# One encoder layer on one core: ffn2 as Strassen's seven products, ffn1 two steps ahead

## The chip, the cores and the metric

One core of one Trainium2 chip. The metric is the device time of one execution in microseconds, the median of several.

## The reference

8192 tokens (512 x 4 x 4) of 512 features go through one encoder layer. Attention mixes, for every token, its own 8 heads after a softmax over products that this kernel reduces to sums per head; what follows is plain:

```python
attn_out = out.reshape(S, H, Wd, NH * depth) @ Wfc.T
o1 = _ln(x + attn_out, g1, be1)
ffn = jax.nn.relu(o1 @ W1.T + b1) @ W2.T + b2      # 512 -> 2048 -> 512
return _ln(o1 + ffn, g2, be2)
```

## The kernel before

Tokens are handled in 16 blocks (NB) of 512 (TB), each as 4 token tiles of 128. dff = 2048 is cut into 16 chunks (NJ) of 128. To keep float32 accuracy at 16-bit speed each operand of ffn1 and ffn2 is split into a high and a low float16 part, scaled by powers of two, and three products (high x high, low x high, high x low) are added in PSUM.

A step is one dff chunk j of one block b. ffn1 (L989) makes the hidden chunk for the 512 tokens: 4 feature chunks x 3 products = 12 matmuls of 512 columns into hps. ScalarE (hidden, L372) writes the high part hhi and the float32 value hf from it, VectorE (hidden_low, L659) writes hlo = hf - hhi. ffn2 (L1002) adds the chunk to 4 accumulators of 128 tokens x 512 features: 12 matmuls of 512 columns. ffn1 runs one step ahead of ffn2. At the end of a block add_ffn (L688) adds the accumulators to the residual o1b into y2; stats and ln2 (L678) normalise y2 in the next block, and SyncE stores it. The last block does its last 6 chunks by token tile (L1119, L875).

The attention and first layer norm of block b+1 ("front") are woven by hand into the steps of block b, as `if j == ...` lines in the block_steps of each engine: VectorE L817, ScalarE L466, TensorE L1134. Their order is: exp_scores, e_parts, weighted_x (TensorE), xbar_out, project_q (TensorE), head_rows, project_out (TensorE), add_attention, stats, layer_norm1, o1_high and o1_low, residual. Two DMA transposes (turn, L241) bring the result into oT for ffn1; turn_x does the same for x, for the scores. SyncE issues all of them in the order of L272 to L279. Every engine works off its own queue in order; semaphores join them. POOL (L287) computes 1/std (inv_std) and the maximum over partitions (token_max).

In block 0 the weights are still being split: W1 and W2 arrive in quarters, high_w1 and high_w2 on ScalarE (L416, L421) and low_w1 and low_w2 on VectorE (L715, L722) turn one quarter at a time (2048 columns) into float16 parts. W1 is staged in the memory of w2, so low_w1 must be through with a quarter before w2 is written there.

## Time and profile before

| | before |
|---|---|
| median of 3 runs | 1436.15 us (1434.34 to 1438.81) |
| the profiled execution: time | 1435.99 us |
| the profiled execution: span | 1434.2 us |
| TensorE clock granted, mean share of 2.4 GHz | 0.993 |

The span is what the trace covers; the 1.8 us beside it lie around it. All times in the trace are counted from the span's start. A matmul's row gives its latency; as matmuls are pipelined, its cost in a stream is the distance to the next one's start. The chain's view gives those distances directly.

### The profile page before, as it was taken

How to read it: one execution, taken by the hardware profiler on the slowest of the kernel's cores; microseconds unless marked ns; L12 is line 12 of the kernel's file. 1: busy time of each engine (PE TensorE's matmuls, PEld its weight loads, DVE VectorE, ACT ScalarE, POOL GpSimd, SP SyncE). 2: the span in 40 equal slices, each digit the busy share in tenths (PEclk: the TensorE clock that was granted, in tenths of full speed). 3: DMA queues.
4: the chain of work that ended last, by engine and by line, in shares of the span. 5: the costliest groups of instructions: out<-in, count | busy, mean ns of one | idle time of the engine just before them, and what ended most of it. 6: DMA issues, size and time to landing. Idle time of an engine off the chain costs nothing.

```text
span 1434.2 us, 20585 instructions
## 1 busy us (share of the span) xinstructions
PE 1413.9 (99%) x8039; PEld 677.3 (47%) x8039; DVE 736.7 (51%) x1506; ACT 523.6 (37%) x790; POOL 56.7 (4%) x93
## 2 busy tenths in 40 slices
PE   7999999999999999999999999999999999999998
PEld 6544444444444444444444444444444444444443
DVE  6766463554545455453564545555454464534524
ACT  6653432334233343332333333333332434322322
POOL 0100000000000000000000000000000000000001
PEclk8999999999999999999999999999999999999999
DMA  9312030321303121021311303122021311200100
GB/s 354 109 30 62 31 82 10 91 31 51 70 1 92 30 84 38 30 70 22 92 30 45 77 1 92 30 61 60 27 66 30 91 30 45 45 0 30 30 30 30
DMA packets 135046, 80.02 MB, mean 56 GB/s; under 512 B 122400, under 2 KB 124192, under 8 KB 130976
## 3 DMA queue, kind: packets, MB, share of 16 engines
q1 hardware_dynamic: 134512, 78.39, 20.8%
q8 instruction: 63, 1.03, 0.3%
q14 instruction: 39, 0.32, 0.1%
q10 hardware_dynamic: 432, 0.27, 0.1%
HBM read 31.47 MB, written 16.78 MB: 34 GB/s over the span
## 4 chain that ended last, share of the span: by engine, by line
PE 96%; SPq 1%; DMA 1%; DVE 1%; POOL 0%; ACT 0%; issue 0%; POOLq 0%; DVEq 0%
PE hps L997 46%; PE acc L1021 15%; PE acc L1022 15%; PE acc L1026 15%; DMA oT<-in_w2T 1%; PE aux L970 1%; PE aux L922 1%; PE aux L960 1%; PE aux L942 1%; SPq L222 1%; PE aux L1067 0%; PE acc L1113 0%; SPq L209 0%; POOL var_eps L328 0%; PE aux L927 0%; DVE y L892 0%
## 5 line engine op out<-in xcount | busy, mean ns | idle before, releaser
L997 PE MATMUL hps<-oT,w1hi 128*128 128x512 f16 x2040 | 606.7, 379 | 0.0
L378 ACT ACTIVATE hhi<-hps,b1S,cc 128x512 f16<-128x512 f32 x250 | 194.3, 777 | 800.3 <-PE hps L997 800.2
L664 DVE TENSOR_TENSOR hlo<-hf,hhi 128x512 f16<-128x512 f32 x250 | 173.1, 692 | 568.7 <-ACT hf L382 568.6
L997 PE MATMUL hps<-oT,w1lo 128*128 128x512 f16 x1020 | 386.6, 379 | 0.0
L1021 PE MATMUL acc<-w,hhi 128*128 128x512 f16 x996 | 377.3, 379 | 0.9 <-ACT hhi L378 0.9
L1022 PE MATMUL acc<-w,hhi 128*128 128x512 f16 x996 | 377.4, 379 | 0.0
L997 PEld LDWEIGHTS hps<-oT,w1hi 128*128 128x128 f16 x2040 | 199.6, 98 | 240.7
L1026 PE MATMUL acc<-w,hlo 128*128 128x512 f16 x996 | 255.6, 379 | 0.0
L382 ACT ACTIVATE hf<-hps,b1S,cc 128x512 f32<-128x512 f32 x250 | 192.3, 769 | 0.0
L997 PEld LDWEIGHTS hps<-oT,w1lo 128*128 128x128 f16 x1020 | 99.8, 98 | 120.4
L1026 PEld LDWEIGHTS acc<-w,hlo 128*128 128x128 f16 x996 | 97.5, 98 | 117.5
L1021 PEld LDWEIGHTS acc<-w,hhi 128*128 128x128 f16 x996 | 97.2, 98 | 115.9 <-issue 3.9
L1022 PEld LDWEIGHTS acc<-w,hhi 128*128 128x128 f16 x996 | 97.3, 98 | 115.1 <-issue 4.6
L694 DVE SCALAR_TENSOR_TENSOR y<-acc,cc,o1b 128x512 f32<-128x512 f32 x60 | 40.9, 744 | 45.1 <-PE acc L1026 45.1
L309 POOL TENSOR_SCALAR var_eps<-mv 128x4 f32<-128x4 f32 x31 | 9.0, 291 | 1079.0 <-DVE mv L635 752.2
L362 ACT ACTIVATE xp<-xb,xsc 128x512 f16<-128x512 f32 x64 | 40.9, 710 | 23.6 <-DVE xsc L549 23.6
L555 DVE SCALAR_TENSOR_TENSOR xp<-xb,xsc,xp 128x512 f16<-128x512 f32 x64 | 43.9, 746 | 0.0
L651 DVE SCALAR_TENSOR_TENSOR yz<-yz,rstd,be1B 128x512 f32<-128x512 f32 x64 | 43.7, 746 | 0.0
L644 DVE SCALAR_TENSOR_TENSOR yz<-yz,mv,g1B 128x512 f32<-128x512 f32 x64 | 43.7, 746 | 0.0
L685 DVE SCALAR_TENSOR_TENSOR y<-y,rstd,be2B 128x512 f32<-128x512 f32 x60 | 42.3, 746 | 0.0
L681 DVE SCALAR_TENSOR_TENSOR y<-y,mv,g2B 128x512 f32<-128x512 f32 x60 | 42.3, 746 | 0.0
L356 ACT ACTIVATE xp<-xb 128x512 bf16<-128x512 f32 x64 | 39.3, 622 | 2.7 <-DMA xb<-in_x 2.7
(174 smaller groups left out, 732.7 us busy)
## 6 DMA issues: line engine op xcount, KB each, us to landing
xb<-in_x SPq DMA_DIRECT2D x16, 1024.0 KB, 5.1
...
```

The lines of the kernel that those rows point to most:

```text
L378: act.activation(hhi[:, s], hps[s][:, :], ACT.Relu, bias=b1S[:, j:j + 1], scale=c1).then_inc(hhi_ready, 1)
L382: act.activation(hf[:, s], hps[s][:, :], ACT.Relu, bias=b1S[:, j:j + 1], scale=c1).then_inc(hf_ready, 1)
L555: dve.scalar_tensor_tensor(xp[:, 1, t], xb[:, slot, t], xsc[:, t:t + 1], xp[:, 0, t], ALU.mult, ALU.subtract).then_inc(xlo_ready, 1)
L644: dve.scalar_tensor_tensor(yz[:, t], yz[:, t], mv[:, 0, t, 0:1], g1B[:, :], ALU.subtract, ALU.mult).then_inc(zg_ready, 1)
L651: dve.scalar_tensor_tensor(yz[:, t], yz[:, t], rstd[:, 0, t:t + 1], be1B[:, :], ALU.mult, ALU.add).then_inc(z_ready, 1)
L664: dve.tensor_tensor(hlo[:, s], hf[:, s], hhi[:, s], ALU.subtract).then_inc(hlo_ready, 1)
L681: dve.scalar_tensor_tensor(y2[:, t], y2[:, t], mv[:, 1, t, 0:1], g2B[:, :], ALU.subtract, ALU.mult).then_inc(z2g_ready, 1)
L685: dve.scalar_tensor_tensor(y2[:, t], y2[:, t], rstd[:, 1, t:t + 1], be2B[:, :], ALU.mult, ALU.add).then_inc(out_ready, 1)
L997: mm = te.matmul(hps[s][:, :].rearrange("p (t k) -> p t k", t=NT), w[:, c, cols_], oT[:, slot, o, :, c], start=(k == 0), stop=(k == 3 * NC ...
L1021: te.matmul(acc[t][:, :], hhi[:, s, tok], w2[:, j // 4, 0, j % 4], start=(j == 0), stop=False)
L1022: te.matmul(acc[t][:, :], hhi[:, s, tok], w2[:, j // 4, 1, j % 4], start=False, stop=False)
L1026: mm = te.matmul(acc[t][:, :], hlo[:, s, tok], w2[:, j // 4, 0, j % 4], start=False, stop=(j == NJ - 1))
```

## The change

ffn2 is computed by Strassen's scheme. A step now covers 256 tokens (two tiles) and two dff chunks: half h of a block, pair k of 8. The hidden values of a step are a 2 x 2 arrangement of 128 x 128 tiles (token tile by dff chunk), the weights are 2 x 2 (dff chunk by half of the 512 output columns). Seven products of sums of these take the place of eight. So hidden now keeps nine tiles in hf, filled by two Relus of 256 columns and three additions on VectorE (hidden_combine); hidden_high and hidden_low make the high and low parts of seven of them (896 columns). The seven products of 256 columns accumulate in macc over 8 steps; drain (six operations on VectorE, twice per block) adds them with their signs straight into the residual o1b, where ln2 also works, so that y2 is gone. w2 now holds seven weight tiles per pair: two are copies and five are combinations, which combine_w2 on POOL makes in block 0, ahead of high_w2 and low_w2 for each pair. ffn1 makes the same columns as before in 24 matmuls of 256 and runs two steps ahead. The front's steps are moved up by one to five steps in all blocks but block 0; the two layer norm steps stand apart; SyncE's store goes behind the transposes, and the residual waits for its landing; the last block's by-tile ending is gone; ScalarE's and VectorE's loops are unrolled.

The diff, cut to its core (eight columns of indentation left out):

```diff
-hhi = sb("hhi", [P, 2, TB], f16)
-hlo = sb("hlo", [P, 2, TB], f16)
-scr = sb("scr", [P, 2, D])
+hf = sb("hf", [P, 2, 9, P])
+hhi = sb("hhi", [P, 2, NM, P], f16)
+hlo = sb("hlo", [P, 2, NM, P], f16)
+wfcF_sb = sb("wfcF", [P, D])
...
+def w2_combined(k):
+    src, o = (w2_f32, 12800) if k % 2 == 0 else (w2_f32, 9216) if k < 5 else (gz_f32, 0)
+    return src[:, o:o + 5 * HD].rearrange("p (m n) -> p m n", m=5)
...
-        store(b - 1)
+        if b + 3 < NB:
+            next_x(b + 3, (b + 3) % 2)
         if b + 2 < NB:
             turn_x(b + 2, b % 2)
-        if b + 3 < NB:
-            next_x(b + 3, (b + 3) % 2)
         if b + 1 < NB:
             turn(b + 1, (b + 1) % 2)
+        store(b - 1)
...
+    def combine_w2(k):
+        pool.wait_ge(dma_w2[k // 2], 16)
+        if k >= 2:
+            pool.wait_ge(w2lo_ready, 2 * (k - 1))
+        st, wc = w2_pair(k), w2_combined(k)
+        whole = st.rearrange("p (c a n) -> p c a n", c=2, a=2)
+        pool.tensor_tensor(wc[:, 0:2], whole[:, :, 0], whole[:, :, 1], ALU.add).then_inc(w2_combined_ready, 1)
+        pool.tensor_tensor(wc[:, 2], w2_part(k, 0, 1), w2_part(k, 1, 1), ALU.subtract).then_inc(w2_combined_ready, 1)
+        pool.tensor_tensor(wc[:, 3], w2_part(k, 1, 0), w2_part(k, 0, 0), ALU.subtract).then_inc(w2_combined_ready, 1)
+        pool.tensor_tensor(wc[:, 4], w2_part(k, 0, 0), w2_part(k, 1, 1), ALU.add).then_inc(w2_combined_ready, 1)
     inv_std(0, mv_ready, 0)
+    combine_w2(0)
+    combine_w2(1)
     token_max(1)
+    for k in range(2, NK):
+        combine_w2(k)
     inv_std(0, mv_ready, 1)
     token_max(2)
...
+    def hidden(g):
+        s, k = g % 2, g % NK
         act.wait_ge(ffn1_done, g + 1)
+        if g >= 2:
+            act.wait_ge(hlo_ready, g - 1)
+        act.activation(hf[:, s, 0:2].rearrange("p m k -> p (m k)"), hps[s][:, 0:2 * P], ACT.Relu,
+                       bias=b1S[:, 2 * k:2 * k + 1], scale=c1).then_inc(hf_ready, 1)
+        act.activation(hf[:, s, 2:9:6], hps[s][:, 2 * P:4 * P].rearrange("p (m k) -> p m k", m=2), ACT.Relu,
+                       bias=b1S[:, 2 * k + 1:2 * k + 2], scale=c1).then_inc(hf_ready, 1)
+    def hidden_high(g):
+        s = g % 2
+        act.wait_ge(h_combined, 3 * (g + 1))
+        if g >= 2:
             act.wait_ge(ffn2_done, g - 1)
...
+    def high_w2(k):
+        act.wait_ge(w1lo_ready, k // 2 + 1)
+        if k == 0:
+            act.wait_ge(w2_squares, 2)
+        act.activation(w2[:, k, 0, 0:2], w2_pair(k).rearrange("p (m n) -> p m n", m=4)[:, 0:4:3], ACT.Copy,
                        scale=sc[:, 3:4]).then_inc(w2hi_ready, 1)
+        act.wait_ge(w2_combined_ready, 4 * (k + 1))
+        if k == NK - 1:
+            act.wait_ge(w2lo_ready, 2 * k)
+        act.activation(w2[:, k, 0, 2:NM], w2_combined(k), ACT.Copy, scale=sc[:, 3:4]).then_inc(w2hi_ready, 1)
...
     squares_w2(3)
+    high_w1(1)
+    act.wait_ge(hidden_scale, 2)
+    act.wait_ge(w2_squares, 2)
+    hidden(0)
     act.wait_ge(w2_scale, 1)
     high_w2(0)
+    hidden(1)
+    hidden_high(0)
+    high_w2(1)
+    hidden_high(1)
     def block_steps(b, slot, front, ahead):
...
+            g = NJ * b + j + 2
+            if g < NJ * NB:
+                hidden(g)
+            if first and j + 2 < NK:
+                high_w2(j + 2)
+            if first and j in (0, 2):
+                high_w1(2 + j // 2)
+            if front:
+                if first and j == 0:
+                    x_squares(1, 1)
+                if first and j == 2:
                     x_high(1, 1)
...
+    def hidden_combine(g):
+        s = g % 2
+        dve.wait_ge(hf_ready, 2 * (g + 1))
+        dve.tensor_tensor(hf[:, s, 3:5], hf[:, s, 0:2], hf[:, s, 2:9:6], ALU.add).then_inc(h_combined, 1)
+        dve.tensor_tensor(hf[:, s, 5:7], hf[:, s, 0:9:8], hf[:, s, 1:3], ALU.subtract).then_inc(h_combined, 1)
+        dve.tensor_tensor(hf[:, s, 7], hf[:, s, 1], hf[:, s, 2], ALU.add).then_inc(h_combined, 1)
+    def hidden_low(g):
+        s = g % 2
+        dve.wait_ge(h_combined, 3 * (g + 1))
         dve.wait_ge(hhi_ready, g + 1)
+        if g >= 2:
             dve.wait_ge(ffn2_done, g - 1)
...
+    def drain(b, half_):
+        h = 2 * b + half_
+        o = o1b[:, b % 2, 2 * half_:2 * half_ + 2].rearrange("p t f -> p (t f)").rearrange("p (q n) -> p q n", n=HD)
+        m = macc[:, :].rearrange("p (q n) -> p q n", n=HD)
+        dve.wait_ge(o1b_ready, b + 1)
+        dve.wait_ge(macc_done, 2 * h + 1)
+        dve.scalar_tensor_tensor(o[:, 2:4], m[:, 0:2], c2, o[:, 2:4], ALU.mult, ALU.add).then_inc(drained, 1)
+        dve.scalar_tensor_tensor(o[:, 0:2], m[:, 2:4], c2, o[:, 0:2], ALU.mult, ALU.add).then_inc(drained, 1)
+        dve.wait_ge(drained, ND * h + 2)
+        dve.scalar_tensor_tensor(o[:, 1:3], m[:, 1:3], c2, o[:, 1:3], ALU.mult, ALU.add).then_inc(drained, 1)
+        dve.wait_ge(macc_done, 2 * h + 2)
+        dve.scalar_tensor_tensor(o[:, 0:4:3], m[:, 4:6], c2, o[:, 0:4:3], ALU.mult, ALU.add).then_inc(drained, 1)
+        dve.wait_ge(drained, ND * h + 3)
+        dve.scalar_tensor_tensor(o[:, 1:3], m[:, 4:6], minus_c2, o[:, 1:3], ALU.mult, ALU.add).then_inc(drained, 1)
+        dve.wait_ge(ffn2_done, NK * (h + 1))
+        dve.wait_ge(drained, ND * h + 5)
+        dve.scalar_tensor_tensor(o[:, 1:3], macc[:, 6 * HD:7 * HD].unsqueeze(1).broadcast_to([P, 2, HD]), c2,
+                                 o[:, 1:3], ALU.mult, ALU.add).then_inc(drained, 1)
...
+    def low_w2(k):
+        dve.wait_ge(w1lo_ready, k // 2 + 1)
+        dve.wait_ge(w2hi_ready, 2 * k + 1)
+        dve.scalar_tensor_tensor(w2[:, k, 1, 0:2], w2_pair(k).rearrange("p (m n) -> p m n", m=4)[:, 0:4:3], sc[:, 3:4],
+                                 w2[:, k, 0, 0:2], ALU.mult, ALU.subtract).then_inc(w2lo_ready, 1)
+        dve.wait_ge(w2hi_ready, 2 * k + 2)
+        dve.scalar_tensor_tensor(w2[:, k, 1, 2:NM], w2_combined(k), sc[:, 3:4],
+                                 w2[:, k, 0, 2:NM], ALU.mult, ALU.subtract).then_inc(w2lo_ready, 1)
...
+    dve.wait_ge(hidden_scale, 3)
+    dve.tensor_scalar(minus_c2, c2, -1.0, None, ALU.mult).then_inc(hidden_scale, 1)
+    low_w1(1)
     dve.wait_ge(r1_done, 1)
     scores_max(1, aux[1][:, 400:400 + NT * NH].rearrange("p (t h) -> p t h", t=NT))
+    hidden_combine(0)
     low_w2(0)
+    hidden_combine(1)
+    hidden_low(0)
     dve.tensor_copy(wrp[:, :, 0], wr_c[:, :, :]).then_inc(wrp_split, 1)
...
+            g = NJ * b + j
+            if first and j + 1 < NK:
+                low_w2(j + 1)
+            if g + 2 < NJ * NB:
+                hidden_combine(g + 2)
+            if g + 1 < NJ * NB:
+                hidden_low(g + 1)
+            if first and j in (0, 2):
+                low_w1(2 + j // 2)
+            if first and j == 0:
                 dve.wait_ge(dma_rows, 16 * 3)
             if first and j == 1:
                 x_scale(1)
+            if first and j == 3:
+                x_low(1, 1, range(NT))
+            if first and j == 6:
+                residual(0, 0)
+            if not first and j == 0:
+                out_stats(b - 1, range(NT))
+            if front:
+                if at(0, 2):
+                    scores_shift(n, mxB[:, :])
+                if at(1, 3):
+                    e_parts(n)
+                if at(2, 4):
+                    xbar_out(n)
+                if at(3, 5):
+                    head_rows(n)
+                if at(4, 8):
+                    add_attention(n, nslot)
+                if ahead and at(4, 6):
+                    x_scale(b + 2)
+                if at(5, 9):
+                    stats(n, 0, yz, y_ready, bn_ready, mv_ready)
+                if ahead and at(6, 8):
+                    x_low(b + 2, slot, range(NT))
+            if j == 7:
+                drain(b, 0)
+            if front:
+                if at(8, 10):
+                    layer_norm1_centre(n)
+                if at(9, 11):
+                    layer_norm1_scale(n)
+                if at(10, 12):
+                    o1_low(n)
+            if not front and j == 9:
+                out_stats(b, range(0, 2))
+            if not first and j == (11 if front else 3):
+                ln2(b - 1, (0, 1), b)
+            if not first and j == (12 if front else 4):
+                ln2(b - 1, (2, 3), b)
+            if not front and j == 13:
+                ln2(b, (0, 1), NB)
+            if ahead and j == 13:
                 scores_sum(b + 2)
                 scores_max(b + 2, None)
+            if front and j == 14:
                 residual(n, nslot)
...
+    def ffn1(g):
+        j, slot = g % NJ, g // NJ % 2
+        half_, pair = j // NK, j % NK
+        hidden_ = hps[g % 2][:, :].rearrange("p (q t k) -> p q t k", q=2, t=2)
+        if g >= 2:
+            te.wait_ge(hf_ready, 2 * (g - 1))
+        if g > 0 and g < NK and g % 2 == 0:
+            te.wait_ge(w1lo_ready, g // 2 + 1)
+        for q in range(2):
+            cols_ = slice((2 * pair + q) * P, (2 * pair + q + 1) * P)
+            k = 0
             for c in range(NC):
+                for w, o in ((w1hi, 0), (w1hi, 1), (w1lo, 0)):
+                    mm = te.matmul(hidden_[:, q], w[:, c, cols_], oT[:, slot, o, 2 * half_:2 * half_ + 2, c],
+                                   start=(k == 0), stop=(k == 3 * NC - 1))
                     k += 1
         mm.then_inc(ffn1_done, 1)
...
+    PRODUCTS = ((5, 3), (0, 4), (1, 5), (4, 2), (2, 0), (3, 1), (6, 6))
+    def ffn2(g):
+        s, h, pair = g % 2, g // NK, g % NK
         te.wait_ge(hhi_ready, g + 1)
         te.wait_ge(hlo_ready, g + 1)
...
         for j in range(NJ):
+            g = NJ * b + j
+            if g + 2 < NJ * NB:
+                if j == NJ - 2:
+                    te.wait_ge(dma_oT, 32 * n)
+                ffn1(g + 2)
+            if front and at(2, 4):
                 weighted_x(n, nslot)
+            if front and at(3, 5):
                 project_q(n, nslot)
+            if front and at(4, 6):
                 project_out(n)
+            if front and n + 1 < NB and at(9, 11):
                 scores(n + 1, slot)
+            ffn2(g)
+    te.wait_ge(bound_ready, 4)
+    ffn1(1)
+    for b in range(NB):
...
```

## Rows read from the trace of the kernel before

**Rows 1.** The page: busy time by engine, and the chain by engine
```profile
PE 1413.9 (99%) x8039; PEld 677.3 (47%) x8039; DVE 736.7 (51%) x1506; ACT 523.6 (37%) x790; POOL 56.7 (4%) x93
PE 96%; SPq 1%; DMA 1%; DVE 1%; POOL 0%; ACT 0%; issue 0%; POOLq 0%; DVEq 0%
```

**Rows 2.** Chain in order of time: start us, length us, what
```profile
567.36 5.18 PE hps L997 x24
575.13 2.59 PE hps L997 x12
653.80 5.18 PE hps L997 x24
```

**Rows 3.** Stretches: busy us and instructions of each engine in one middle block
```profile
653.80:740.25 86.45, 86.45 (x496) 40.66 (x494) 44.12 (x91) 30.50 (x47) 3.07 (x5) 1.00 0.20 51
```

**Rows 4.** Instructions in order of time, TensorE, early: start us, us, engine, line
```profile
34.59 1.09 PE L1059 MATMUL hps<-oT 128*128 128x128 bf16 x16 [1.54 <-DMA oT<-in_w2T]
35.52 5.12 PE L1067 MATMUL aux<-wr_c,xb 128*128 128x8 f32 x32
```

**Rows 5.** Instructions in order of time, TensorE, a step with weighted_x
```profile
598.27 0.95 PE L922 MATMUL aux<-ep,xp 128*128 128x24 bf16 x32
599.08 0.35 PE L927 MATMUL aux<-ep,masks_b 128*128 128x24 bf16 x8
```

**Rows 6.** Groups of instructions, VectorE: busy us, mean ns of one, idle before
```profile
L664 DVE TENSOR_TENSOR hlo<-hf,hhi 128x512 f16<-128x512 f32 x250 | 173.1, 692 | 568.7 <-ACT hf L382 568.6
L694 DVE SCALAR_TENSOR_TENSOR y<-acc,cc,o1b 128x512 f32<-128x512 f32 x60 | 40.9, 744 | 45.1 <-PE acc L1026 45.1
L675 DVE TENSOR_TENSOR o1b<-yz,b2B 128x2048 f32<-128x2048 f32 x16 | 36.6, 2285 | 0.0
```

**Rows 7.** Instructions in order of time, VectorE, the same middle block
```profile
574.05 0.69 DVE L664 TENSOR_TENSOR hlo<-hf,hhi 128x512 f16<-128x512 f32 x1 [1.90 <-ACT hf L382]
574.66 2.46 DVE L631 BATCH_NORM_STATS2 bn<-y 128x6 f32<-128x512 f32 x4
590.20 0.18 DVE L562 TENSOR_TENSOR e<-ee,xisc 128x32 f32<-128x32 f32 x1
591.19 0.19 DVE L576 TENSOR_TENSOR ep<-e,ep 128x32 bf16<-128x32 f32 x1
612.83 2.73 DVE L555 SCALAR_TENSOR_TENSOR xp<-xb,xsc,xp 128x512 f16<-128x512 f32 x4
```

**Rows 8.** Instructions in order of time, ScalarE, the same step
```profile
598.48 0.78 ACT L378 ACTIVATE hhi<-hps,b1S,cc 128x512 f16<-128x512 f32 x1 [3.73 <-PE hps L997]
599.15 0.77 ACT L382 ACTIVATE hf<-hps,b1S,cc 128x512 f32<-128x512 f32 x1
```

**Rows 9.** Groups of instructions, ScalarE: copies from PSUM of 256 and 512 columns
```profile
L442 ACT ACTIVATE scr<-hps 128x256 f32<-128x256 f32 x2 | 0.7, 380 | 1.8 <-PE hps L1051 1.8
L446 ACT ACTIVATE wfcS<-acc 128x512 f32<-128x512 f32 x1 | 0.6, 598 | 0.0
```

**Rows 10.** DMA issues: kind, count, KB where given, us to landing
```profile
oT<-gzb SPq DMA_TRANSPOSE x30, 4.5
```

**Rows 11.** Instructions in order of time, VectorE, scores of block 1
```profile
49.35 0.21 DVE L523 TENSOR_REDUCE rmx<-rp 128x8 f32<-128x32 f32 x1
```

**Rows 12.** Instructions in order of time, POOL: the all-reduce and its follower
```profile
55.35 2.52 POOL L303 PARTITION_ALL_REDUCE mxB<-rmx  x1 [17.25 <-issue]
65.26 0.25 POOL L316 TENSOR_SCALAR spare<-half 128x4 f32<-128x4 f32 x1 [7.39 <-issue]
```

**Rows 13.** Groups of instructions, POOL: its tensor_tensor of four columns
```profile
L311 POOL TENSOR_TENSOR rstd<-var_eps,half 128x4 f32<-128x4 f32 x31 | 33.0, 1063 | 2.6
```

**Rows 14.** Instructions in order of time, TensorE: ffn1 of block 1 begins
```profile
134.96 0.59 PE L997 MATMUL hps<-oT,w1hi 128*128 128x512 f16 x2
```

**Rows 15.** Instructions in order of time, the end: TensorE's and VectorE's last
```profile
1427.08 0.38 PE L1130 MATMUL acc<-w,xb 128*128 128x512 f16 x1
1430.96 0.75 DVE L892 SCALAR_TENSOR_TENSOR y<-y,rstd,be2B 128x512 f32<-128x512 f32 x1 [0.77 <-POOL rstd L330]
```

More of the change, by code:

```diff
@@ L481, in block_steps @@
-                    if ahead and j == 5:
-                        x_squares(b + 2, slot)
-                    if ahead and j == 6:
-                        x_high(b + 2, slot)
-                    if first:
-                        if j == 0:
-                            high_w1(1)
-                        if j == 1:
-                            high_w2(1)
-                        if j in (4, 6):
-                            high_w1(j // 2)
-                        if j in (5, 7):
-                            high_w2((j - 1) // 2)
@@ new lines, in block_steps @@
+                    if first and j + 2 < NK:
[6 more added lines that the diff above has]
+                        if first and j == 2:
+                            x_high(1, 1)
+                        if j == (3 if first else 1):
+                            exp_scores(b + 1)
+                        if ahead and j == (5 if first else 3):
+                            x_squares(b + 2, slot)
+                        if ahead and j == (7 if first else 5):
+                            x_high(b + 2, slot)
+                        if j == (12 if first else 10):
+                            o1_high(b + 1)
@@ new lines, in out_stats, with ln2 @@
+            def out_stats(b, ts):
+                dve.wait_ge(drained, ND * (2 * b + ts[-1] // 2 + 1))
+                for t in ts:
+                    dve.bn_stats(bn[:, 1, t], o1b[:, b % 2, t]).then_inc(bn2_ready, 1)
+                for t in ts:
+                    dve.wait_ge(bn2_ready, NT * b + t + 1)
+                    dve.sem_inc(dve_passed, 1)
+                    dve.bn_aggr(mv[:, 1, t], bn[:, 1, t]).then_inc(mv2_ready, 1)
+            def ln2(b, ts, stds):
+                dve.wait_ge(rstd_ready[1], stds)
+                for t in ts:
+                    o = o1b[:, b % 2, t]
+                    dve.scalar_tensor_tensor(o, o, mv[:, 1, t, 0:1], g2B[:, :],
@@ L852, in block_steps @@
                         x_scale(1)
-                    if ahead and j == 6:
-                        x_scale(b + 2)
-                    if ahead and j == 7:
-                        x_low(b + 2, slot, range(NT))
-                    if j == 2:
-                        scores_shift(n, mxB[:, :])
-                    if j == 3:
-                        e_parts(n)
-                        if first:
-                            x_low(1, 1, range(NT))
-                    if j == 10:
-                        stats(n, 0, yz, y_ready, bn_ready, mv_ready)
@@ L905, in _ @@
+            out_stats(NB - 1, (2, 3))
+            ln2(NB - 1, (2,), NB + 1)
+            ln2(NB - 1, (3,), NB + 2)
         @block.tensor
@@ L981, in ffn1_first @@
                         te.wait_ge(w1lo_ready, 1)
+                    for q in range(2):
+                        for c in range(NC):
+                            for w, o in (((w1hi, 0), (w1hi, 1)), ((w1lo, 0),))[part]:
+                                mm = te.matmul(hidden_[:, q], w[:, c, q * P:(q + 1) * P], oT[:, 0, o, 0:2, c],
+                                               start=(part == 0 and q == 0 and c == 0 and o == 0),
+                                               stop=(part == 1 and q == 1 and c == NC - 1))
@@ L1154, in block_steps @@
-                    if front or j < NJ - NTAIL:
-                        ffn2(NJ * b + j, j, b)
-                    elif j == NJ - 1:
-                        ffn2_by_token_tile(b)
-                    if front and j == NJ - 1:
-                        te.wait_ge(dma_oT, 32 * n)
-                        ffn1(NJ * n, 0, nslot)
-            block_steps(0, 0, True)
-            for b in range(1, NB - 1):
-                block_steps(b, b % 2, True)
-            block_steps(NB - 1, 1, False)
+                    ffn2(g)
```

334 lines of the change are left out of this document (86 added, 248 removed).

## Prediction

> **What bounds the kernel now.** I read the page's busy shares and chain first: TensorE is busy 99% of the span and carries 96% of the chain [rows 1]. The change is worth what it does to TensorE's queue, plus any wait that it opens there. Next the chain in order of time [rows 2]: twelve matmuls of 512 columns take 2.59 us, 216 ns each, and from block to block (567.36 to 653.80) 86.44 us pass. A step (one dff chunk) is 24 such matmuls, 5.18 us; 16 steps make 82.9 us, and the next block's attention matmuls the other 3.57 us. Nothing is left for a gap. VectorE is busy 44.1 us and ScalarE 30.5 us of a block [rows 3]; both have room.
>
> **TensorE's columns.** A new step (256 tokens, two dff chunks) has 24 ffn1 and 21 ffn2 matmuls of 256 columns: 45 x 256 columns for 24 x 512, 6% fewer. No row has a 16-bit matmul of 256 columns. Neighbours: sixteen of 128 columns, each with a weight load, take the 0.93 us from 34.59 to 35.52, 58 ns each [rows 4], and 512 columns take 216; the line between gives 111 ns at 256, half of the long one 108. I take 110, near the line, as a fixed part per matmul shows in both. Loads of 128 columns don't set the pace: 32 matmuls with a load each pass in the 0.81 us from 598.27 to 599.08, 25 ns each [rows 5]. Step: 45 x 0.110 = 4.95 us, 0.23 less, -59 us over 256 steps (-82 at 108 ns, -47 at 111).
>
> The Trainium skill (TensorE: Matmul & The Clock Gate, Back-to-back issue gap) gives N/2.4 + 2.5 ns, 109.2 ns at 256 columns; an estimate by it would be 9 us below my sum.
>
> **VectorE's step.** f32 tensor_tensor takes 692 ns at 512 columns and 2285 at 2048 [rows 6]: 1.04 ns a column and 0.16 us. A queued one starts early: 574.05 to 574.66 is 0.61 us for an operation of 0.69, and four scalar_tensor_tensor take 2.73, 0.66 apart for 0.744 [rows 6, 7]. hidden_combine (256, 256, 128 columns) is then 0.34 + 0.34 + 0.21, hidden_low (896 columns) 1.01: 1.90 us a step where hlo took 0.61. A drain is six operations of 512 columns from PSUM, 4.2 us with its three waits on itself, two per block, for four adds (2.7 us). VectorE's block: 44.1 + 16 x 1.29 + 8.4 - 2.7 = 70.4 us, of 84. On average it fits; what counts is where its queue lies in TensorE's way.
>
> In a step that TensorE starts at T, ffn1 is in at T+2.64, ScalarE begins 0.21 us later (598.27 to 598.48) [rows 5, 8], and two Relus of 256 columns take 0.46 + 0.55 us (0.67 apart and 0.77 long at 512; a copy falls from 598 to 380 ns when halved) [rows 8, 9]. So hidden_combine starts at T+3.86 and hidden_low ends near T+5.8; TensorE wants it at T+7.6, in the next step. 1.8 us of cover, and 4.95 - 1.90 = 3.05 us per step for other work. Stats (2.46 and the aggregates, 2.8), x_low, centre, scale, ln2 (2.7 each), residual (2.3) and o1_low (2.4) [rows 6, 7] all fit singly. x_squares, x_high and o1_high now stand ahead of hidden_high on ScalarE, but hidden_low wants that copy only a step later, so they cost nothing. The store is queued behind the transposes on SyncE; residual, which now waits for its landing, stands two steps after ln2, some 5 us more than the store needs. The transposes land 4.5 us after issue [rows 10], four steps before ffn1 reads them: nothing.
>
> **The junctions.** The seven products fill the accumulators, so ffn2's first step of a half waits for drain. Drain starts at T+5.77, its third operation ends at T+7.96; TensorE is there at T+7.59. Its fifth and sixth end at T+9.3 and T+10.1, for products 5 and 7 at 9.3 and 10.0. The last wait sums all: 0.55 us per junction. Queued behind the drain are combine, low and, at a block's start, out_stats and scores_shift: e_parts then ends at T+7.4 of step 1, and weighted_x wants it at T+7.6: just covered, 0. 30 junctions after block 0: +16.5 us.
>
> **Block 0.** POOL now builds five of the seven w2 combinations per pair. Before, rmx was written at 49.35 and the all-reduce stood at 55.35; its follower, which waits for nothing, began at 65.26 [rows 11, 12]. I read this as 5.8 us ahead of the all-reduce, 2.5 in it and 7.4 behind it. With low_w1(1) now ahead of scores_max, rmx comes at 52.0 and combine_w2(2) starts near 67.6. A combine (1280 columns in four operations) has no row: from below VectorE's rate, 4 x 0.16 + 1.3 = 2.0 us [rows 6]; from above 1.06 us more per operation, POOL's own time for 4 columns [rows 13], 6.2 us. I take 3.7, nearer to VectorE's row, the only one of such a length.
>
> The Trainium skill (GPSIMD Engine Reference, Elementwise) has 4497 ns for 2048 columns, an estimate of 2.8 us; it would end block 0 some 1 to 2 us sooner.
>
> High_w2(2), with high_w1(2) and x_squares behind it on ScalarE's queue, waits for that: w2(2) 71.3 to 72.6, high_w1(2) to 74.6, low_w1(2) on VectorE to 76.9. TensorE, out of work at 64.3, waits for w1lo: 12.6 us. From there VectorE is the slower one: per step it has 1.90, low_w2's 512 and 1280 columns (2.2 us at 1.04 ns a column) and in turn low_w1 2.3, x_low 2.7 with e_parts 1.2 (590.20 to 591.38) [rows 7], xbar_out 1.8, residual 2.3 with x_scale. Step by step: iterations 1 to 7 begin at 76.9, 81.8, 89.3, 97.3, 103.2, 108.1, 116.2; weighted_x waits for 97.3; o1_low ends at 147.5, the transposes let ffn1(16) start at 152.0 and block 0 ends at 162, with ffn1(16) and (17) done. Without these two (5.3 us) that is 156.7, against 134.96 before [rows 14]: +21.7 us, the gain of its own steps included.
>
> **Tail.** The last matmul goes in at 1427.08 and the last store's data stands at 1431.7, 2.5 us before the end [rows 15]: 6.9 us from TensorE's end. Now drain runs 3.5 us past it, then out_stats, POOL and two normalised tiles: 12.1 us. +5.2.
>
> **Sum**, on the profiled execution (span 1434.2, time 1435.99, at the median 1436.15): +21.7 - 240 x 0.23 (55.2) + 16.5 + 5.2 = -11.8: span 1422.4, time 1424.
>
> **Rivals.**
> 1. VectorE's operations don't overlap: each costs its full length, a step 2.23 us and drain 4.5. Drain then starts 0.33 us later and lasts 0.3 longer: +0.52 per junction (+16 us), e_parts ends past T+8.4 and weighted_x waits 0.85 us in 13 blocks (+11), block 0 +5: 1456, slower. It decides from 2.1 us per VectorE step. Against it: the starts in [rows 7]. 17%. The Trainium skill (VectorE: DVE Perf Modes, The DRAIN you can't avoid) says that the next operation starts only when the pipe has emptied; the trace's 0.61 us for a 0.69 us operation does not agree.
> 2. A 256-column matmul costs 120 ns, as each needs its load hidden in half the time: the step is 5.40 us and the change does not do what it says: 1424 + 256 x 0.45 = 1539. From 115 ns on there is no gain. Against it: 25 ns per load [rows 5]. 5%.
> 3. POOL's 7.4 us are not charged to combine_w2: block 0 loses 7 us less: 1417. 15%.
> 4. The drain's start is earlier or its reads shorter, and junctions are free: 1408. 13%.
> 5. Forecast as summed: 50%, own range 1415 to 1435.
>
> **How the numbers follow.** Low end: 108 ns (-20) alone or free junctions give 1404 to 1408. High end: rival 1 in part, POOL at its upper bound (+4): 1448. 0.3% (4.3 us) is what a measurement of this kernel can tell from no change: faster is below 1431.8. Of the forecast's 50%, 40 lie below that and 10 within 0.3%; of rivals 3 and 4, 25 and 3; rivals 1 and 2 are slower. Faster 0.65, same 0.13, slower 0.22.
>
> **What the profile would show.** Right: twelve matmuls of 256 columns in 1.32 us; VectorE busy 83 to 86% of a middle block, its combine-to-low stretch 1.9 us; blocks of 83.9 us (16 x 4.95 + 3.57 + 1.1); waits of ffn2's first matmuls of a half for drain, under 1 us each; one TensorE wait of some 12 us near 64 us for w1lo, with POOL idle before it. Wrong: waits of weighted_x or ffn2 for hlo in middle blocks (rival 1), a matmul pace above 0.115 (rival 2), or waits for dma_oT, which I cost at nothing after block 0.

## The result, and the profile after

| | before | after |
|---|---|---|
| median | 1436.68 us (10 runs, 1434.34 to 1440.87) | 1431.45 us (10 runs, 1428.54 to 1434.19) |
| profiled execution: time, span | 1435.99, 1434.2 us | 1430.76, 1428.9 us |
| TensorE clock granted, mean share | 0.993 | 0.985 |

The ratio is 0.9959, with an interval of 0.9945 to 0.9973: 0.4% faster. The prediction was 1424, a gain of 12.1 us; 5.2 came.

The page of the kernel after, busy time by engine and the chain by engine, answers to [rows 1]:

```profile
PE 1361.9 (95%) x13415; PEld 1198.2 (84%) x13415; DVE 1164.0 (81%) x2415; ACT 656.4 (46%) x1058; POOL 85.1 (6%) x122
PE 81%; DVE 12%; issue 2%; DMA 2%; SPq 1%; ACT 1%; POOL 1%; DVEq 0%; POOLq 0%; ACTq 0%
```

TensorE is busy for 52 us less, and the span is only 5.3 us shorter: 47 us went into waits, mostly for VectorE, which now carries 12% of the chain. The middle blocks come first: the chain's pace (start, length, what) and one block's stretch (busy us of PE, PEld, DVE, ACT, POOL; clock; DMA), which answer to [rows 2, 3].

```profile
616.85 2.62 PE hps L1049 x24
...
621.76 2.62 PE hps L1049 x24
```
```profile
676.54:760.08 83.54, 82.73 (x830) 72.86 (x829) 69.50 (x148) 38.30 (x63) 3.02 (x5) 1.00 0.25 53
```

A matmul of 256 columns costs 2.62 / 24 = 109.2 ns and a step 4.91 us; the block takes 83.54 us: 16 x 4.91, the 3.57 of the attention matmuls, and 1.4 more, 0.70 for each of two junctions (the places where a half ends). The chain there:

```profile
630.50 0.12 PE macc L1070
...
630.73 0.42 DVE hf L684
631.14 0.20 DVE hf L685
631.35 1.00 DVE hlo L693
632.35 0.66 DVE o1b L715
...
633.71 0.76 DVE o1b L718
...
634.60 0.27 PE macc L1068
```

Ahead of drain (L715 to L725) VectorE's queue holds two combines (L684, L685) and hidden_low (L693), so that TensorE's first ffn2 matmul of the next half (L1068) waits.

Block 0 is where the forecast and the trace part. POOL, in order of time (all-reduce, then the first and last operation of combine_w2(2), and two operations of the later ones):

```profile
58.78 0.55 POOL L311 PARTITION_ALL_REDUCE mxB<-rmx  x1 [12.27 <-issue]
66.50 1.25 POOL L337 TENSOR_TENSOR w<-gzb 128x512 f32<-128x512 f32 x1 [7.17 <-issue]
...
69.09 0.71 POOL L340 TENSOR_TENSOR w<-gzb 128x256 f32<-128x256 f32 x1
...
77.74 2.87 POOL L337 TENSOR_TENSOR w<-o1b 128x512 f32<-128x512 f32 x1 [4.67 <-DVE w L780]
...
87.83 1.57 POOL L340 TENSOR_TENSOR gzb<-o1b 128x256 f32<-128x256 f32 x1
```

VectorE in order of time, the same stretch:

```profile
73.12 2.35 DVE L771 SCALAR_TENSOR_TENSOR w1lo<-w,sc,w1hi 128x2048 f16<-128x2048 f32 x1 [10.71 <-ACT w1hi L440]
...
77.85 0.42 DVE L684 TENSOR_TENSOR hf<-hf 128x256 f32<-128x256 f32 x1
...
79.39 1.25 DVE L561 TENSOR_SCALAR xsq<-xsq 128x4 f32<-128x4 f32 x1
...
85.06 1.48 DVE L684 TENSOR_TENSOR hf<-hf 128x256 f32<-128x256 f32 x1
...
87.20 1.61 DVE L693 TENSOR_TENSOR hlo<-hf,hhi 128x896 f16<-128x896 f32 x1
88.74 2.81 DVE L771 SCALAR_TENSOR_TENSOR w1lo<-w,sc,w1hi 128x2048 f16<-128x2048 f32 x1
```

L684 takes 0.42 us at 77.85, where POOL's operation of 77.74 is the one that stands still, and 1.48 at 85.06, beside a POOL that works; low_w1 takes 2.35 us alone and 2.81 beside POOL; an operation of four columns (L561) takes 1.25, and 0.16 at 121.80, where POOL has nothing to do. From 78 to 112 us 16 operations of VectorE are more than 0.1 us longer than the same operations elsewhere in this trace, 9.8 us together. POOL's 512 columns take 1.25 us alone and 2.87 at 77.74. The two engines hold each other up.

TensorE's waits from 50 to 172 us (total, times, longest) and the chain into block 1, which answers to [rows 14]:

```profile
PE hps L1049 <- DVE w1lo L771: 8.8, 1, 8.8
PE macc L1068 <- DVE hlo L693: 7.3, 3, 4.1
PE aux L967 <- DVE ep L597: 6.4, 1, 6.4
PE hps L1049 <- DMA oT<-gzb: 3.3, 1, 3.3
```
```profile
151.96 2.29 DVE gzb L677
...
154.27 5.14 DMA oT<-gzb
...
159.46 4.16 PE hps L1049 x24
```

Block 0 ends at 171.0 us, against a forecast of 162. The tail answers to [rows 15]: VectorE's last operation, for the last store, is

```profile
1425.49 0.75 DVE L746 SCALAR_TENSOR_TENSOR o1b<-o1b,rstd,be2B 128x512 f32<-128x512 f32 x1
```

and the last matmul ends at 1417.1, 11.8 us before the end of the span.

### The profile page after: what moved, and what is told of

The parts are those of the page before. It is cut to its first block, busy times and chain, and to the rows that moved or that the text cites. A ratio compares the mean times of both kernels' runs of the same rounds, so it can differ in the third digit from the quotient of the medians.

```text
span 1428.9 us, 32379 instructions
## 1 busy us (share of the span) xinstructions
PE 1361.9 (95%) x13415; PEld 1198.2 (84%) x13415; DVE 1164.0 (81%) x2415; ACT 656.4 (46%) x1058; POOL 85.1 (6%) x122
## 4 chain that ended last, share of the span: by engine, by line
PE 81%; DVE 12%; issue 2%; DMA 2%; SPq 1%; ACT 1%; POOL 1%; DVEq 0%; POOLq 0%; ACTq 0%
PE hps L1049 39%; PE macc L1068 13%; PE macc L1070 12%; PE macc L1069 12%; DVE hlo L693 3%; DVE o1b L718 2%; DVE o1b L716 1%; DVE o1b L715 1%; DVE hf L684 1%; DMA gzb<-in_w2T 1%; PE aux L1015 1%; PE aux L1005 1%; PE aux L967 1%; PE aux L987 1%; DVE hf L685 1%
## 5 line engine op out<-in xcount | busy, mean ns | idle before, releaser
L1049 PE MATMUL hps<-oT,w1hi 128*128 128x256 f16 x4080 | 684.7, 273 | 12.2 <-DVE w1lo L771 8.8
L1049 PE MATMUL hps<-oT,w1lo 128*128 128x256 f16 x2040 | 557.4, 273 | 0.0
L1068 PE MATMUL macc<-w,hhi 128*128 128x256 f16 x1792 | 490.9, 274 | 21.8 <-DVE o1b L718 12.4
L1069 PE MATMUL macc<-w,hhi 128*128 128x256 f16 x1792 | 490.7, 274 | 0.0
L1070 PE MATMUL macc<-w,hlo 128*128 128x256 f16 x1792 | 490.7, 274 | 0.0
L1049 PEld LDWEIGHTS hps<-oT,w1hi 128*128 128x128 f16 x4080 | 399.9, 98 | 60.0 <-issue 9.3
L417 ACT ACTIVATE hhi<-hf 128x896 f16<-128x896 f32 x256 | 242.7, 948 | 345.0 <-PE macc L1070 257.0
L406 ACT ACTIVATE hf<-hps,b1S,cc 128x256 f32<-128x256 f32 x256 | 144.2, 563 | 372.8 <-PE hps L1049 371.3
L683 DVE TENSOR_TENSOR hf<-hf 128x256 f32<-128x256 f32 x256 | 108.3, 423 | 219.4 <-ACT hf L408 219.2
L693 DVE TENSOR_TENSOR hlo<-hf,hhi 128x896 f16<-128x896 f32 x256 | 279.2, 1091 | 0.0
L1068 PEld LDWEIGHTS macc<-w,hhi 128*128 128x128 f16 x1792 | 175.7, 98 | 62.3 <-issue 30.7
L1069 PEld LDWEIGHTS macc<-w,hhi 128*128 128x128 f16 x1792 | 176.0, 98 | 24.3 <-issue 5.0
L1070 PEld LDWEIGHTS macc<-w,hlo 128*128 128x128 f16 x1792 | 176.1, 98 | 21.2
L408 ACT ACTIVATE hf<-hps,b1S,cc 128x256 f32<-128x256 f32 x256 | 142.2, 555 | 0.0
L684 DVE TENSOR_TENSOR hf<-hf 128x256 f32<-128x256 f32 x256 | 110.3, 431 | 0.0
L685 DVE TENSOR_TENSOR hf<-hf 128x128 f32<-128x128 f32 x256 | 74.4, 291 | 0.0
```

The source lines that it names most:

```text
L406: act.activation(hf[:, s, 0:2].rearrange("p m k -> p (m k)"), hps[s][:, 0:2 * P], ACT.Relu, bias=b1S[:, 2 * k:2 * k + 1], scale=c1).then_i ...
L408: act.activation(hf[:, s, 2:9:6], hps[s][:, 2 * P:4 * P].rearrange("p (m k) -> p m k", m=2), ACT.Relu, bias=b1S[:, 2 * k + 1:2 * k + 2], s ...
L417: act.activation(hhi[:, s], hf[:, s, 1:8], ACT.Copy).then_inc(hhi_ready, 1)
L683: dve.tensor_tensor(hf[:, s, 3:5], hf[:, s, 0:2], hf[:, s, 2:9:6], ALU.add).then_inc(h_combined, 1)
L684: dve.tensor_tensor(hf[:, s, 5:7], hf[:, s, 0:9:8], hf[:, s, 1:3], ALU.subtract).then_inc(h_combined, 1)
L685: dve.tensor_tensor(hf[:, s, 7], hf[:, s, 1], hf[:, s, 2], ALU.add).then_inc(h_combined, 1)
```

## The experiments

Twelve runs, each beside the kernel before on the same chip (medians 1435.8, 1436.2 and 1436.5). "After" below is the changed kernel's median, 1431.45. A run of one execution has no interval; it is read where the difference is several times the spread of some 3 us, and its trace is read beside it.

### 1. What POOL's combines cost

```diff
-pool.tensor_tensor(wc[:, 2], w2_part(k, 0, 1), w2_part(k, 1, 1), ALU.subtract)
+pool.tensor_tensor(wc[:, 2, 0:4], w2_part(k, 0, 1)[:, 0:4], w2_part(k, 1, 1)[:, 0:4], ALU.subtract)
```
(and so for all four; high_w2 and low_w2 read the staged W2 in place of the combinations)

> POOL's combine_w2 works on 4 columns per operation, and high_w2 and low_w2 read staged W2 of the same size in place of the combinations (the output is not the reference's). Theory: block 0 is late because POOL's tensor_tensor and VectorE's operations hold each other up: in the changed kernel a 256-column add of VectorE took 1.48 us instead of 0.42 while POOL was adding. Then no VectorE operation of block 0 is stretched, low_w1(2) ends some 3 us earlier, ffn1 of block 1 starts near 147 us instead of 159.3, and the time is 1417 to 1420. Rival: VectorE's queue in block 0 is simply too full, whatever POOL does: only the 3 us of POOL's own time ahead of w1lo come off, ffn1 of block 1 starts near 156, the time is 1427 to 1429.

1421.38 us. VectorE's operations have their own length again:

```profile
86.87 0.42 DVE L687 TENSOR_TENSOR hf<-hf 128x256 f32<-128x256 f32 x1
...
87.74 1.09 DVE L697 TENSOR_TENSOR hlo<-hf,hhi 128x896 f16<-128x896 f32 x1
```

ffn1(17) starts at 156.89 in place of 166.21, 9.3 us earlier, and the time falls by 10.1: the combines, their own time and the hold-ups together, are worth about what block 0 had over the forecast. TensorE's first wait, for w1lo, falls from 8.8 to 5.8 us, which is POOL's own time in front of it; the rest of the 9.3 comes later. Runs 6 and 12 are about the hold-ups alone.

### 2. What drain costs

```diff
-dve.scalar_tensor_tensor(o[:, 2:4], m[:, 0:2], c2, o[:, 2:4], ALU.mult, ALU.add)
+dve.scalar_tensor_tensor(o[:, 2:4, 0:2], m[:, 0:2, 0:2], c2, o[:, 2:4, 0:2], ALU.mult, ALU.add)
```
(and so for all six, so that most of the sum is left out of the output)

> The six operations of drain work on 4 columns each (most of the output is not computed). Theory: each junction between halves costs TensorE 0.68 us, all of it waiting for drain: a middle block falls from 83.54 to 82.2 us (16 x 4.91 + 3.57), 31 junctions give 21 us and the tail 3 us: 1405 to 1408. Rival: the 0.68 us is fetching or issuing at the boundary: the block stays above 83 us and only the tail's 3 us go.

1405.85 us: the junctions' waits are gone. The block from 165.20 takes 82.17 us, 16 x 4.91 + 3.57 and nothing more than rounding:

```profile
165.20:247.37 82.17, 82.17 (x832) 73.44 (x831) 63.62 (x148) 38.25 (x63) 2.59 (x4) 1.00 0.23 54
```

### 3. Block 1's maxima without POOL

```diff
-    token_max(1)
+te.transpose(aux[0][0:NH, 0:P], rmx[:, :], ident).then_inc(rmxT_done, 1)
+dve.tensor_reduce(topmax[:, :], aux[0][0:NH, 0:P], AX.X, ALU.max).then_inc(topmax_ready, 1)
```
(with the product that spreads the maxima over the partitions, as the kernel does it for block 0)

> Block 1's maximum over partitions is made by TensorE and VectorE, as block 0's is, so POOL has no all-reduce between combine_w2(1) and combine_w2(2). Theory: the 5.9 us ahead of the all-reduce and the 7.2 us behind it are what TensorE waits for near 64 us: combine_w2(2) starts near 56 instead of 66.5, the wait for w1lo of 8.8 us goes, ffn1 of block 1 starts 8 to 9 us earlier, 1422 to 1424. Rival: VectorE has too much to do in block 0 in any case, and what is won at 64 us is lost again by block 1: 1429 to 1432.

1426.23 us, ratio to before 0.9933 (0.9906 to 0.9959), 5.2 us under the changed kernel. combine_w2(2) starts at 58.73 in place of 66.50. But only 2.7 us of that are left at ffn1(16) (156.74 for 159.46) and 4.4 at ffn1(17), as ffn1(16) there took 2.79 us and not 4.16. That 1.7 us looks like chance and not like a gain of the edit: in runs 7, 11 and 12, whose block 0 is that of the changed kernel, ffn1(16) took 2.79 too, and in run 2 4.46. Most of the early start is given back on VectorE: its queue is the slower one, and it now meets POOL from the first pair on, so that its operations from 62 to 112 us are held up by 12.6 us in place of 9.8. POOL's first operation took

```profile
58.73 2.98 POOL L337 TENSOR_TENSOR w<-gzb 128x512 f32<-128x512 f32 x1 [12.90 <-DVE w L779]
```

So the 7.7 us by which the combine starts earlier are on the path, but worth 5 in the median and 2.7 at ffn1(16), where the expectation had 8 to 9.

### 4. hidden_low ahead of hidden_combine

```diff
+if g + 1 < NJ * NB:
+    hidden_low(g + 1)
 if g + 2 < NJ * NB:
     hidden_combine(g + 2)
-if g + 1 < NJ * NB:
-    hidden_low(g + 1)
```

> VectorE's two calls of a step change places: hidden_low(g+1) goes ahead of hidden_combine(g+2). hidden_low's inputs are there a step earlier, so it moves into the time in which VectorE waits for ffn1, and drain starts 1.0 us earlier, at T+4.8: third operation done at T+6.95 (TensorE there at T+7.55), fifth at T+8.3 (T+8.9), sixth at T+9.1 (T+9.5). Theory: all junctions are free, block 82.2 us, 1409 to 1412. Rival: the junction wait comes from VectorE's total load, and the order does not matter, or the wait moves to the next ffn2 for hlo: 1428 to 1432.

1407.53 us, ratio to before 0.9801 (0.9773 to 0.9829). The same work on VectorE, in another order. hidden_low(g+1) needs ffn1(g+1), which is long through; hidden_combine(g+2) waits for ffn1(g+2), which has just begun. In the old order hidden_low and drain stand behind that wait. A block is now as long as with the drain cut away:

```profile
222.45:304.62 82.17, 82.17 (x832) 73.46 (x831) 70.07 (x148) 38.38 (x63) 3.71 (x5) 1.00 0.22 54
```

A junction was (83.54 - 82.17) / 2 = 0.69 us; 30 of them are 21 of the 23.9 us gained. Another 1.4 us had been gained by the end of block 0 (169.59 for 170.96).

### 5. The price of halving alone, in the kernel before

```diff
-mm = te.matmul(hps[s][:, :].rearrange("p (t k) -> p t k", t=NT), w[:, c, cols_], oT[:, slot, o, :, c], ...)
+for e in range(2):
+    mm = te.matmul(hps[s][:, e * 256:(e + 1) * 256].rearrange("p (t k) -> p t k", t=2), w[:, c, cols_],
+                   oT[:, slot, o, 2 * e:2 * e + 2, c], ...)
```
(and so for the three matmuls of ffn2)

> The kernel before with one edit: every ffn matmul of 512 columns is issued as two of 256, the same weights and the same columns, no Strassen, 6144 matmuls more. It measures the price of the narrower matmul by itself. By the 109.2 ns that the changed kernel's trace shows for one, two cost 218.4 where one of 512 cost 216: 6144 x 2.4 ns = 14.7 us, so about 1451 us. Rival A, no fixed part (108 ns each): 1436. Rival B, rival 2 of the prediction (120 ns each, as the loads don't hide): +147 us, 1583.

1455.03 us. From block to block (the chain in order of time):

```profile
401.80 5.24 PE hps L998 x48
...
576.61 5.24 PE hps L998 x48
```

48 matmuls take 5.24 us, 109.2 ns each, as in the kernel after. The two starts are two blocks apart: 87.41 us each against 86.44, and 16 x 0.965 = 15.4 us. The other 3.4 us of the 18.8 by which the span grew arose in the first 52 us (TensorE's first matmuls with w1lo stand at 51.69 against 48.19): the granted clock from 30 to 70 us was 0.79 in this execution against 0.91.

### 6. The combines on VectorE

```diff
-    for k in range(2, NK):
-        combine_w2(k)
 ...
 if first and j + 1 < NK:
     low_w2(j + 1)
+if first and j + 2 < NK:
+    combine_w2_dve(j + 2)
```
(combine_w2_dve: the same four operations, issued by VectorE)

> The changed kernel with combine_w2 for pairs 2 to 7 made by VectorE, after low_w2 of the pair before, and not by POOL. Theory (a combine on POOL holds VectorE's operations up by some 2.6 us, and the first of them starts late): VectorE's own combine costs about 2.0 us (1280 columns at 1.04 ns and 4 x 0.16), so it has about 0.6 us less per pair to do, and the start is 7 us earlier, of which, as with the all-reduce taken off POOL, some 4 us should be kept: 1423 to 1427. Rival (POOL's combines cost VectorE next to nothing): VectorE, which sets block 0, gets 6 x 2.0 = 12 us more work, less the 4 of the earlier start: 1438 to 1441.

1426.06 us, ratio 0.9929 (0.9912 to 0.9946), 5.4 us under the changed kernel. VectorE's page row and its queue at the first of them:

```profile
PE 1362.6 (96%) x13415; PEld 1199.6 (84%) x13415; DVE 1163.9 (82%) x2439; ACT 656.5 (46%) x1058; POOL 59.8 (4%) x98
```
```profile
62.37 0.69 DVE L778 TENSOR_TENSOR w<-gzb 128x512 f32<-128x512 f32 x1
62.97 0.42 DVE L779 TENSOR_TENSOR w<-gzb 128x256 f32<-128x256 f32 x1
...
63.97 0.42 DVE L681 TENSOR_TENSOR hf<-hf 128x256 f32<-128x256 f32 x1
```

VectorE does 24 operations more (2439 for 2415). Queued, a combine takes it 1.6 us (62.37 to 63.97), six take 9.6, and its busy time stays at 1164 us. So being held up by POOL's combines (the 9.8 us above, none of which is left in this trace) was as long as the combines themselves on VectorE. Only four of POOL's six met a working VectorE; the first two, from 66.50 on, fell into its wait. Moving them to POOL had taken nothing off it. What the run gained is the earlier start: ffn1(16) begins at 155.66 for 159.46.

### 7. A longer VectorE step: rival 1's condition, made by hand

```diff
+if not first:
+    dve.wait_ge(added, g - NJ)
+    dve.tensor_tensor(scr2[:, :], g2B[:, 0:HD], be2B[:, 0:HD], ALU.add).then_inc(added, 1)
```

> The changed kernel with one f32 addition of 256 columns (0.35 us queued) added to VectorE after hidden_low in every step from block 1 on: its step of combine and low becomes 2.25 us long, the length of rival 1 of the prediction. If rival 1's pricing holds: drain starts 0.35 us later, 30 junctions +10 us, and e_parts ends about 1 us later, so that weighted_x waits in 14 blocks, +12 to 15 us: 1453 to 1457. Rival (e_parts has more cover than the prediction worked out): the junctions alone, 1440 to 1443. Rival (VectorE's load doesn't matter): 1431.

1447.32 us, +15.9, between the two expectations. A block takes

```profile
345.76:430.48 84.72, 82.91 (x833) 73.05 (x831) 74.73 (x164) 38.38 (x63) 3.13 (x5) 1.00 0.22 52
```

84.72 us, 1.18 more. The 29 waits for drain grew from 11.5 to 21.2 us, 0.33 each and two per block, as expected; the other 0.5 are in front of weighted_x, where 0.85 was expected. Rival 1's mechanism is real, both waits appear, but at a lower price: 14 x 1.18 = 16.5 us, where the prediction has 16 + 11 = 27 behind block 0.

### 8 and 9. Combinations of the edits that gained

> The changed kernel with both edits that gained: hidden_low ahead of hidden_combine (1407.5 alone) and block 1's maxima made by TensorE and VectorE with no all-reduce in POOL's queue (1426.2 alone, 5.2 us under the changed kernel). If the two gains lie in different places (junctions after block 0, the first wait of block 0) they add: 1402 to 1404. Rival: with the new order VectorE's backlog in block 0 sets its end whatever the start, as low_w2 and low_w1 are then all that counts: 1406 to 1408, no further gain.

1406.31 us (0.9793, 0.9776 to 0.9809), 1.2 under run 4, where the rival had put it; four executions of each don't tell 1.2 from nothing. The two traces show a gain, though a part of it only: ffn1(16) begins 3.8 us earlier (154.28 for 158.09), its 24 matmuls take 5.30 us for 4.46 at a lower granted clock, and ffn1(17) begins 2.6 earlier. As in run 3, more than half of the 8.9 us by which combine_w2(2) starts earlier (58.12 for 67.04) is lost on VectorE: POOL waits four times, 23.2 us together, for buffers that low_w2 frees.

> The changed kernel with hidden_low ahead of hidden_combine (1407.5 alone) and combine_w2 for pairs 2 to 7 made by VectorE (1426.1 alone, 5.4 us under the changed kernel). Two gains that lie in different places: 1402 to 1404. Rival: as with the maxima taken off POOL (1406.3 with the new order, only 1.2 below it alone), the new order already takes most of what an earlier start of block 0 can give: 1405 to 1408.

1404.61 us (0.9773, 0.9757 to 0.979), 2.9 under run 4, at the edge between the two expectations, which four executions don't part. This is the fastest version by its median: 32 us under the kernel before, 27 under the changed one. In it the waits for w1lo fell from 12.5 us (run 4) to 3.8.

### 10. The extra operation in the new order

The edits of runs 4 and 7 together.

> The changed kernel with hidden_low ahead of hidden_combine and the same extra f32 addition of 256 columns (0.35 us) in VectorE's step from block 1 on that cost 15.9 us in the old order. Theory (the old order paid because the two combines stand ahead of hidden_low and drain in the step where TensorE waits; with hidden_low first there is cover of over 0.35 us at both places): 1407 to 1409. Rival (VectorE is so full that each addition comes back wherever it stands): 1420 to 1424.

1418.54 us, 11.0 over run 4: both expectations miss. A block takes 82.75 us (400.74 to 483.49), 0.58 more than in run 4. The junctions stay free; 0.53 of it is weighted_x, which e_parts lets go late:

```profile
432.85 0.38 issue
433.23 0.94 PE aux L972 x32
```

(0.94 us for 32 matmuls that take 0.79 where nothing waits). 14 x 0.58 = 8.1 us. Of the other 3, 2.7 arose before block 0's first steps, where the edit changes nothing: 32 matmuls took 6.93 us in this execution and 4.04 in that of run 4, at a granted clock from 30 to 40 us of 0.77 against 0.95.

```profile
36.26 6.93 PE L1119 MATMUL aux<-wr_c,xb 128*128 128x8 f32 x32
```
```profile
35.78 4.04 PE L1114 MATMUL aux<-wr_c,xb 128*128 128x8 f32 x32
```

Without them the run would be near 1416, and both expectations still miss. The new order gives cover at the junction, not in front of weighted_x.

### 11. The schedule not moved

```diff
-return j == (step_first if first else step)
+return j == step_first
```
(on VectorE and TensorE, and the four steps of ScalarE in the same way)

> The changed kernel with one part undone: every block keeps the later steps that block 0 has for the front (scores_shift at 2 and not 0, e_parts at 3, weighted_x at 4, o1_low at 12 and so on), on all engines alike. TensorE reads oT for ffn1 two steps before the block ends, at step 14; o1_low at 12 ends about step 12.6 + 2.4 us, and the two transposes land 4.5 us and more behind it. Theory (the moved schedule is what covers the transposes): a wait for oT of 2 to 5 us in each of 14 blocks: 1460 to 1500. Rival (the transposes still just land in time; the move was not needed): 1429 to 1433, or below it by the weighted_x cover that is then larger.

1546.14 us, worse than either expected. One block, and TensorE's waits for oT from 180 to 1400 us (total, times, longest):

```profile
443.16:532.75 89.59, 83.25 (x833) 72.91 (x831) 69.15 (x148) 38.30 (x63) 3.20 (x5) 1.00 0.20 49
```
```profile
PE hps L1049 <- DMA oT<-gzb: 48.5, 13, 4.0
```

This block is 6.1 us longer than the changed kernel's. Others lose up to 3.7 us more, as the granted clock falls behind the wait (24 matmuls take 4.46 us at 436.41, 2.79 at 527.67); the mean of 14 is 8.1 us more, 114 in all. The wait for oT is 3.6 of this block's 6.1, so the theory has its wait, of the size that it named; what it left out is the rest. VectorE is busy for the same 69 us, but from 493 to 523 us, from drain at step 7 to o1_low at step 12, it hardly stops:

```profile
493.00:523.00 30.00, 27.70 (x276) 24.06 (x274) 29.86 (x54) 12.76 (x18) 1.28 (x2) 1.00 0.39 89
```

The late steps put drain, both layer norms and x_low behind one another, and hidden_low with them; the chain runs through VectorE from 489.97 to 523.34, where o1_low ends, and only then through the transposes. The moved schedule is worth 115 us because it spreads VectorE's load and so lets the transposes start in time; the run does not part the two.

### 12. POOL beside VectorE, alone

```diff
 for b in range(1, NB - 1):
+    for i in range(16):
+        pool.wait_ge(added, 16 * (b - 1) + i)
+        pool.tensor_tensor(scr2[:, :], g2B[:, 0:HD], be2B[:, 0:HD], ALU.add).then_inc(added, 1)
     inv_std(1, mv2_ready, b - 1)
```

> The changed kernel with sixteen f32 additions of 256 columns on POOL in each of blocks 1 to 14, behind the all-reduce; nobody reads them, and POOL has nothing else to do there (0.71 us each alone, 11.4 us together). It measures what POOL's tensor_tensor costs VectorE by itself. Theory (the two hold each other up, 2.6 us of VectorE for the 3.3 us of one combine in block 0): VectorE's busy time in a middle block grows from 69.5 us to about 75 to 79, single operations beside POOL's take 1.5 to 3 times as long while those elsewhere in the block keep their time, POOL's additions take over 1 us, and as they fall on the block's start, where e_parts is just covered, the time becomes 1445 to 1480. Rival (what stretched in block 0 is due to something else there, the DMA or ScalarE's weight copies): busy 69.5, additions 0.71, time 1431.

1507.56 us, 76 more, from work that nobody reads. One block, POOL's sixteen, and VectorE beside them:

```profile
551.96:640.65 88.69, 84.33 (x832) 73.78 (x831) 75.41 (x148) 38.30 (x63) 17.99 (x22) 0.98 0.22 50
```
```profile
713.16 16.47 POOL L356 TENSOR_TENSOR scr<-g2B,be2B 128x256 f32<-128x256 f32 x16 [7.01 <-issue]
```
```profile
714.13 1.66 POOL L356 TENSOR_TENSOR scr<-g2B,be2B 128x256 f32<-128x256 f32 x1
```
```profile
714.13 1.08 DVE L698 TENSOR_TENSOR hlo<-hf,hhi 128x896 f16<-128x896 f32 x1
715.13 2.46 DVE L736 BATCH_NORM_STATS2 bn<-o1b 128x6 f32<-128x512 f32 x4
...
718.30 0.42 DVE L688 TENSOR_TENSOR hf<-hf 128x256 f32<-128x256 f32 x1
718.64 0.95 DVE L689 TENSOR_TENSOR hf<-hf 128x256 f32<-128x256 f32 x1
719.51 0.81 DVE L690 TENSOR_TENSOR hf<-hf 128x128 f32<-128x128 f32 x1
...
722.10 0.70 DVE L592 CAST ep<-e 128x32 bf16<-128x32 f32 x1
```

VectorE's busy time in the block grows from 69.5 to 75.4 us, in the same 148 instructions, and POOL's additions start 1.03 us apart and last 0.96 on average, for 0.71 alone. The theory holds, its price in time was too low: 5.15 us in this block, x 14 = 72, because the additions fall where e_parts is made and TensorE waits for it 3.6 us; behind the wait the granted clock is lower, and TensorE is busy 1.6 us longer (84.33 for 82.73). The growth is not even: most operations are either of their own length or some 0.53 us longer (0.42 to 0.95, 0.28 to 0.81, 0.17 to 0.70), as if they had waited for one of POOL's to end, and the four of BATCH_NORM_STATS2, with one input, keep their 2.46 us. It goes the other way, too: hidden_low keeps its 1.08, and POOL's addition that starts with it is the one that takes 1.66.

The Trainium skill (SBUF — State Buffer, Who interferes with whom) says that VectorE's second read interface is the only one of GpSimd (POOL here), that it is an exclusive lock held for a whole instruction, and that a VectorE operation with two SBUF inputs, or one in a two-port mode, as a cast or tensor_scalar can be, contends for it: whoever comes first has it, and the other stands still. The traces agree: the operations that stretched are additions of two SBUF tiles and casts here, and tensor_scalar of four columns in block 0 of the changed kernel; the statistics did not. Of drain, one of whose two inputs lies in PSUM, only four operations met POOL's, in one block, and kept their 0.74 to 0.75 us.

## Why the prediction was wrong

The sum was span 1422.4; the trace has 1428.9. By its own steps:

- **TensorE's columns:** 110 ns taken, 109.2 measured, the step 4.91 for 4.95 us. Right in kind, 0.04 us off, 9 us over 240 steps. The estimate by the Trainium skill (TensorE: Matmul & The Clock Gate, Back-to-back issue gap), 109.2, is what the trace shows; run 5 finds the same price in the other kernel.
- **VectorE's step:** 1.90 us taken. From combine's start to low's end the chain has 0.34 + 0.42 + 0.20 + 1.00 (one wait on itself in it). VectorE's middle block was forecast at 70.4 us and is 69.5. Right.
- **The junctions:** 0.55 us, measured 0.69, 30 times: 21 for 16.5. The right place and cause (runs 2 and 4), 4.5 us under. The middle block, 83.9 forecast, is 83.54: that it comes so near is in part luck, as the two errors go against each other.
- **After block 0**, from there to TensorE's end: 1248.3 us forecast, 1246.1 measured. In it are 2.1 us of waits for hlo in the last block, which the forecast did not have. **Tail:** 12.1, measured 11.8.
- **Block 0: the step that failed.** "Block 0 ends at 162" was 171.0: its term is +30.7 and not +21.7. The start came even sooner than forecast: a combine undisturbed takes 3.3 us (3.7 taken), combine_w2(2) begins at 66.5 (67.6), w1lo's wait is 8.8 us (12.6), and VectorE's second iteration begins at 82.6 (81.8). What failed is "iterations 1 to 7". Measured, they begin at 75.4, 82.6, 91.6, 101.9, 109.8, 114.7 and 122.8: the first four are 7.2, 9.0, 10.3 and 7.9 us long for 4.9, 7.5, 8.0 and 5.9 forecast, 8.1 us together, and the last two, where POOL has no combine, are as forecast. These four hold the 9.8 us of held-up operations. The prediction priced combine_w2 on POOL's queue alone and put its cost on VectorE's at nothing. So o1_low ends at 154.2 and not 147.5, 6.7 us late. The transposes add 0.7 (5.14 for 4.5, and a little before them). The remaining 1.6 is the clock: ffn1(16) took 4.16 us for 2.62 and ffn2(14) behind it 0.3 more, and the granted clock from 152 to 171 us was 0.91.
- **Errors together:** +9.0 in block 0, -2.2 after it, -0.3 in the tail: the 6.5 us of the span. So the gain was less than half of what was forecast, mostly for one cost that had been put at nothing.

The rivals: rival 1 did not happen (a queued VectorE operation still starts before the one ahead ends, L715 to L716 0.66 us for 0.75), and run 7 gives the price of a step as long as it had it, behind block 0: 16 and not 27 us. Rival 2 is excluded (run 5). Rival 3 is not the case: the 7.2 us behind the all-reduce do stand before combine_w2(2), but run 3 shows that they and the all-reduce are worth 5 at most. Rival 4's condition can be made, by the order of two calls (run 4); that the time is then its 1408 is in part luck, as that sum held neither block 0's 9 us nor the longer junctions.

That cover lay in the prediction's own numbers: drain started at T+5.77 because hidden_combine's wait for ffn1(g+2) stood ahead of it, and hidden_low, whose ffn1 was a step old, stood behind that wait too. "Queued behind" was worked out only for the work after the drain.

What stays open: why the granted clock fell behind the same wait in some executions and not in others, and how the 9.3 us of run 1 divide beyond the 3.0 of its first wait, as held-up operations and later starts overlap there.
